# Two key halves of a row of heads folded into one VectorE pass for the softmax maxima

## What was changed

For a row of scores, max(q.k0, q.k1) = relu(q.(k0 - k1)) + q.k1, where k0 and k1 are the two halves of the keys. The kernel makes k0 - k1 once, stores it as a third half of the keys in DRAM and loads it with each group's keys. In five of eight quads of slots per half group (one quad: two key halves for two sides), side 0 has a "difference" slot and a "sum" slot in place of two plain ones: TensorE makes q.(k0 - k1) in the first, ScalarE takes its positive part into SBUF (`fold`, between the two exponentials of a step), and VectorE adds the sum slot's scores from PSUM and takes the maximum in one tensor_tensor_reduce. Such a quad has three VectorE passes instead of four, and one more ScalarE pass. The first group stays as it was. The fifth slot goes from steps 3 and 11 to steps 5 and 13, so that a quad falls into one step and a transpose is the third slot of its step, behind the value product. VectorE's loop over the groups is unrolled.

```diff
@@ -36,6 +36,9 @@
 assert len(PERIOD) % MAX_BANKS == 0
+FOLDED = (0, 1, 3, 5, 6)
+KEYS = S + HALF
+LOWEST = -3.0e38
 BIG = 1e6
...
@@ -110,6 +113,9 @@
         hT = r3[:].rearrange("p (k n) -> p k n", k=KC)
+        k_less = wgu_flat[:, 512:1024]
+        k_less_parts = r1[:, 7168:8192].rearrange("p (a n) -> p a n", a=PARTS)
+        above = r1[:, 7168:8192].rearrange("p (b n) -> p b n", b=2)
         ov = r1[:, 8192:9216].rearrange("p (b n) -> p b n", b=2)
         vg = r1[:, 9216:9728].rearrange("p (b t n) -> p b t n", b=2, t=TT)
@@ -226,13 +234,43 @@
             return side, pair // TT, (pair // 2) % (TT // 2), pair % 2
-        block = ctx.enter_context(nc.Block())
+        def role(first, kind, u):
+            if kind != "unit":
+                return "transpose"
+            u = u % HALF_UNITS
+            if first or u % 2 or u // 4 not in FOLDED:
+                return "unit"
+            return "sum" if u // 2 % 2 else "difference"
         def slots_before(g, n):
...
                 return n - (n > 2)
             return g * len(PERIOD) + (n - 1)
+        in_period = [sum(role(False, *PERIOD[m]) == "difference" for m in range(n)) for n in range(len(PERIOD) + 1)]
+        def differences_before(g, n):
+            if isinstance(g, int) and g == 0:
+                return 0
+            return (g - 1) * in_period[-1] + in_period[n]
+        def reads_before(g, n):
+            if isinstance(g, int) and g == 0:
+                return slots_before(g, n)
+            return g * (len(PERIOD) - in_period[-1]) + (in_period[-1] + n - 1 - in_period[n])
+        def step_slots(s):
+            first = LEAD + 4 * s + (s > 5) + (s > 13)
+            return [divmod(n, len(PERIOD)) for n in range(first, first + 4 + (s % 8 == 5))]
+        assert step_slots(15)[-1] == (1, LEAD - 1)
+        block = ctx.enter_context(nc.Block())
         @block.sync
@@ -301,6 +339,10 @@
                     sp.dma_start(dst, parts_st[r, n % 2]).then_inc(parts_out[n % 2], 16)
+                if n == 2:
+                    sp.wait_ge(k_less_low, 1)
+                    sp.dma_start(k_parts_d[:, :, S:KEYS].rearrange("a p n -> p a n"), k_less_parts)\
+                        .then_inc(k_less_out, 16)
...
@@ -607,6 +652,10 @@
                 if 1 <= n <= FIRST_UNITS:
                     cast_parts(n - 1)
+                if n == 2:
+                    act.wait_ge(k_less_ready, 1)
+                    nc.scalar.activation(k_less_parts[:, 0, :].bitcast(f32r), k_less, ACT.Copy)\
+                        .then_inc(k_less_high, 1)
                 if n >= FIRST_UNITS:
                     cast_parts(n)
@@ -630,7 +679,22 @@
                 nc.scalar.activation(ov[:, half, :], ps[:, 4, :], ACT.Copy).then_inc(o_read, 1)
-            def group(g, first=False):
+            def fold(g, n):
+                k = in_period[n]
+                act.wait_ge(max_slot, slots_before(g, n) + 1)
+                if not (isinstance(g, int) and g == 1 and k < 2):
+                    act.wait_ge(max_read, reads_before(*last_sum(g, k)) + 1)
+                nc.scalar.activation(above[:, k % 2, :], ps[:, 5 + n % MAX_BANKS, :], ACT.Relu)\
+                    .then_inc(above_ready, 1)
+            sum_slots = [n for n in range(len(PERIOD)) if role(False, *PERIOD[n]) == "sum"]
+            def last_sum(g, k):
+                return (g, sum_slots[k - 2]) if k >= 2 else (g - 1, sum_slots[k - 2])
+            def group(g, first=False, last=False):
                 for s in range(16):
                     for i in range(2):
@@ -640,14 +704,20 @@
                                              ps[:, 2 * i:2 * i + 2, :].rearrange("p b n -> p (b n)"),
                                              ACT.Exp, scale=DH ** -0.5).then_inc(probs_ready, 1)
+                        if i == 0:
+                            for ahead, n in step_slots(s):
+                                if last and ahead or role(first and not ahead, *PERIOD[n]) != "difference":
+                                    continue
+                                fold(g + ahead, n)
                     if s == 0 and not first:
                         read_o(g - 1, 1)
...
             group(0, first=True)
-            with act.Fori(0, NKV - 1) as i:
+            with act.Fori(0, NKV - 2) as i:
                 group(i + 1)
+            group(NKV - 1, last=True)
             read_o(NKV - 1, 1)
@@ -823,6 +893,11 @@
                 V.copy_predicated(v, q_mask[n % 2].bitcast(i32), za).then_inc(clean_ready, 1)
+            def k_less_off():
+                dve.wait_ge(k_less_high, 1)
+                V.tensor_tensor(k_less_parts[:, 1, :], k_less, k_less_parts[:, 0, :], ALU.subtract)\
+                    .then_inc(k_less_low, 1)
             def high_off(n):
                 dve.wait_ge(high_ready, n + 1)
@@ -861,15 +936,26 @@
                     if first and (kind, u) == ("transpose", 1):
                         continue
+                    part = role(first, kind, u)
+                    if part == "difference":
+                        continue
                     dve.wait_ge(max_slot, slots_before(g, n) + 1)
                     bank = ps[:, 5 + n % MAX_BANKS, :]
...
                         side, h, t, kh = max_unit(u)
                         slot = ((2 * side + h) * (TT // 2) + t) * 2 + kh
-                        V.reduce_max(mxh[:, half, slot:slot + 1], bank, AX).then_inc(max_read, 1)
+                        if part == "sum":
+                            k = differences_before(g, n)
+                            dve.wait_ge(above_ready, k)
+                            r = above[:, (k - 1) % 2, :]
+                            V.tensor_tensor_reduce(out=r, in0=bank, in1=r, scale=1.0, scalar=LOWEST, op0=ALU.add,
+                                                   op1=ALU.max, accum_out=mxh[:, half, slot:slot + 1])\
+                                .then_inc(max_read, 1)
+                        else:
+                            V.reduce_max(mxh[:, half, slot:slot + 1], bank, AX).then_inc(max_read, 1)
                         if u == HALF_UNITS - 1:
-                            dve.wait_ge(max_read, slots_before(g, n) + 1)
+                            dve.wait_ge(max_read, reads_before(g, n) + 1)
                             split_max(g, half)
                     else:
...
@@ -910,6 +1000,11 @@
                 start_unit(n, n - 1 if n > 0 else None)
+                if n == 1:
+                    dve.wait_ge(clean_ready, 2)
+                    V.tensor_tensor(k_less, zq[0], zq[1], ALU.subtract).then_inc(k_less_ready, 1)
+                if n == 3:
+                    k_less_off()
             high_off(FIRST_UNITS - 1)
@@ -931,7 +1026,7 @@
             period(1, divisors=(0,), wait_sent=False)
-            with dve.Fori(2, NKV) as g:
+            for g in range(2, NKV):
                 period(g)
@@ -1223,10 +1318,16 @@
                         continue
-                    if not first:
-                        pe.wait_ge(max_read, slots_before(g, n) + (1 - MAX_BANKS))
-                    elif n >= MAX_BANKS:
-                        pe.wait_ge(max_read, slots_before(g, n - MAX_BANKS) + (n != 5))
+                    m = n - MAX_BANKS
+                    gm, m = (g, m) if m >= 0 else (g - 1, m + len(PERIOD))
+                    first_m = first or isinstance(gm, int) and gm == 0
+                    if not first or n >= MAX_BANKS:
+                        if first and n == 5:
+                            pe.wait_ge(max_read, 2)
+                        elif role(first_m, *PERIOD[m]) == "difference":
+                            pe.wait_ge(above_ready, differences_before(gm, m) + 1)
+                        else:
+                            pe.wait_ge(max_read, reads_before(gm, m) + 1)
                     bank = ps[:, 5 + n % MAX_BANKS, :]
                     if kind == "unit":
@@ -1236,8 +1337,8 @@
                                 pe.wait_ge(k_in[par], in_ring(g, par))
                         r = slice(side * SIDE, side * SIDE + SROWS)
-                        T.matmul(bank, q_ring[r, par, half, h, t * P:(t + 1) * P],
-                                 k_ring[r, par, kh * HALF:(kh + 1) * HALF],
+                        keys = S if role(first, kind, u) == "difference" else kh * HALF
+                        T.matmul(bank, q_ring[r, par, half, h, t * P:(t + 1) * P], k_ring[r, par, keys:keys + HALF],
                                  start=True, stop=True).then_inc(max_slot, 1)
                     else:
@@ -1300,7 +1401,7 @@
                         pv(g - 1, 1 - par, 15)
                     slots(2)
-                    if s % 8 == 3:
+                    if s % 8 == 5:
                         slots(1)
                 slots(len(PERIOD) - done)
```

(18 more changed lines are left out.)

## The program it belongs to

```python
h = layernorm(x) * (1 + ca) + sa                       # 1024 tokens x 512
q, k, v = bitnet_linear(h, ...)                        # sign weights, a scale per column
# 32 query heads of 16 columns, 8 groups of 4 heads share a key head and a value head
scores = einsum('bhqd,bhkd->bhqk', q, k) / sqrt(16)    # 1024 x 1024 per head
attn = softmax(scores, axis=-1)                        # needs a maximum over all 1024 keys per query
out = einsum('bhqk,bhkd->bhqd', attn, v)
x = x + ga * bitnet_linear(out, o_weight, o_scale)
x = x + gb * moe(layernorm(x) * (1 + cb) + sb)         # 16 experts, top 2, and a shared expert
```

## Baseline

| | before |
|---|---|
| median of 3 runs | 749.74 us (749.02 to 751.73) |
| profiled execution, its own time | 753.56 us |
| its span | 751.8 us |
| TensorE / VectorE / ScalarE busy, whole span | 670.3 / 504.7 / 357.9 us |
| window 300 to 340 us (inside attention): TensorE / VectorE / ScalarE busy | 37.60 / 36.27 / 28.33 us |
| row maximum of one slot (L870), back to back | four in 2.48 us, 0.62 us each |
| ScalarE copy of a 128x512 PSUM bank (L631) | 598 ns |

### One profiled run, no edit

The page is one execution under the profiler, slowest core; times in us unless marked ns, Lnnn a source line. Parts: engine busy times, 40 slices in busy tenths (PEclk is TensorE's granted clock), DMA queues, the critical chain, the costliest instruction groups (busy, mean ns, idle before and its releaser), DMA issues.

```text
span 751.8 us, 10935 instructions
## 1 busy us (share of the span) xinstructions
PE 670.3 (89%) x3189; PEld 316.6 (42%) x3189; DVE 504.7 (67%) x1000; ACT 357.9 (48%) x456; POOL 182.6 (24%) x245
## 2 busy tenths in 40 slices
PE   3898888999999999999998798995899999999991
PEld 2443443333333333333333232232564467667540
DVE  6664896899999999999997694069342235455253
ACT  2652115767677776776765567703510023333220
POOL 1024444122222420413213011045207100000073
PEclk9999896999999999999999899997779999999996
DMA  8655125317132261323229100151204325555273
GB/s 324 282 149 142 45 71 202 109 27 222 45 72 79 53 210 35 65 78 72 74 74 297 43 23 18 43 237 57 112 1 177 103 81 160 166 168 151 88 220 114
DMA packets 44589, 88.10 MB, mean 117 GB/s; under 512 B 16848, under 2 KB 17488, under 8 KB 42896
## 3 DMA queue, kind: packets, MB, share of 16 engines
q1 hardware_dynamic: 21872, 42.84, 17.7%
q0 software_dynamic: 18224, 36.74, 16.7%
q10 hardware_dynamic: 4464, 8.13, 3.1%
HBM read 55.28 MB, written 32.11 MB: 116 GB/s over the span
## 4 chain that ended last, share of the span: by engine, by line
PE 62%; DVE 18%; DMA 7%; issue 6%; POOL 3%; ACT 2%; SPq 1%; DVEq 0%; POOLq 0%; ACTq 0%
PE ps L1117 24%; PE ps L1273 15%; PE ps L1239 14%; DVE mxh L870 13%; PE ps L1434 4%; DMA rt<-o_d 3%; DMA sgu_sb<-in_wqkv 2%; POOL wgu_sb L547 2%; PE ps L1408 2%; DMA o_d<-r 1%; PE ps L1428 1%; PE ps L1259 1%; DVE tmp L961 1%; DMA wgu_sb<-moe_d,pos 1%; DMA r<-inv_d 0%
## 5 line engine op out<-in xcount | busy, mean ns | idle before, releaser
L870 DVE TENSOR_REDUCE mxh<-ps 128x1 f32<-128x512 f32 x512 | 319.4, 681 | 44.4 <-PE ps L1239 40.0
L640 ACT ACTIVATE rx<-ps 128x1024 f32<-128x1024 f32 x256 | 247.8, 1021 | 115.1 <-PE ps L1259 114.5
L1239 PE MATMUL ps<-k_ring,q_ring 48*128 48x512 f32 x512 | 184.8, 485 | 20.2 <-DVE mxh L870 11.1
L1239 PEld LDWEIGHTS ps<-k_ring,q_ring 48*128 48x128 f32 x512 | 74.7, 188 | 189.5 <-DVE mxh L870 181.5
L1273 PE MATMUL ps<-rx,r 128*32 128x512 f32 x1024 | 142.2, 617 | 0.8 <-ACT rx L640 0.7
L1117 PE MATMUL ps<-r,sgu_sb 128*128 128x512 f32 x208 | 96.9, 626 | 2.0 <-ACT r L667 2.0
L1259 PE MATMUL ps<-q_ring,k_ring 50*128 50x512 f32 x512 | 93.4, 416 | 3.0 <-issue 1.6
L400 POOL DMA_DIRECT2D q_ring<-rt x32 | 18.6, 586 | 197.3 <-DVE rt L902 197.3
L1117 PEld LDWEIGHTS ps<-r,sgu_sb 128*128 128x128 f32 x208 | 41.3, 202 | 52.9 <-issue 50.5
L1117 PE MATMUL ps<-wgu_sb,r 128*128 x248 | 59.0, 381 | 1.4 <-issue 1.4
L1060 DVE TENSOR_SCALAR r<-ps,mcol 128x128 f32<-128x128 f32 x124 | 42.3, 403 | 26.6 <-PE ps L1408 26.6
(11 more groups left out here) (179 smaller groups left out, 538.6 us busy)
## 6 DMA issues: line engine op xcount, KB each, us to landing
r<-rows_d SPq DMA_DIRECT2D x31, 256.0 KB, 3.2
moe_d<-r ACTq DMA_DIRECT2D x31, 256.0 KB, 3.1
rows_d<-c_bc POOLq DMA_DIRECT2D x3, 2560.0 KB, 12.0
wgu_sb<-in_wmod SPq DMA_DIRECT2D x1, 4096.0 KB, 25.0
q_parts_d<-wgu_sb SPq DMA_DIRECT2D x16, 256.0 KB, 3.2
q_ring<-q_parts_d POOLq DMA_DIRECT2D x32, 128.0 KB, 3.2
o_d<-r SPq DMA_DIRECT2D x16, 256.0 KB, 2.0
r<-in_wd SPq DMA_DIRECT2D x1, 4096.0 KB, 12.8
```

The source lines that it names most:

```text
L640: nc.scalar.activation(probs[:, (2 * s + i) % 4, :], ps[:, 2 * i:2 * i + 2, :].rearrange("p b n -> p (b n)"), ACT.Exp, scale=DH ** -0.5).t ...
L870: V.reduce_max(mxh[:, half, slot:slot + 1], bank, AX).then_inc(max_read, 1)
L1239: T.matmul(bank, q_ring[r, par, half, h, t * P:(t + 1) * P], k_ring[r, par, kh * HALF:(kh + 1) * HALF], start=True, stop=True).then_inc(ma ...
```

## Measured

Run time went down by 0.73%.

The changed kernel takes 746.78 us (median of 20 runs, 741.04 to 754.59) beside 751.76 us for the kernel before in the same runs: ratio 0.9927, 95% interval 0.9904 to 0.9951, some 5.5 us faster by the ratio, which leaves out the executions of a second, slower state of the chip; the medians lie 5.0 us apart. The forecast was 744.5 us. The profiled execution fell from 753.56 to 745.29 us, its span from 751.83 to 743.56 us.

The account below looks back on a forecast made before the run. The prediction took a 2.70 us loop of waits through TensorE's order, not VectorE's passes, to bound a plain attention step. Its terms, -10 + 3 + 2, gave about -5 us: 744.5 us, from 735 to 754.

Parts of the forecast that it names:

- dropped passes would not shorten a plain step: Attention loop, folded steps: expected to stay near 2.70 us, or lose a little to the two-operand pass.
- a loop: Chain of waits through TensorE's order in an attention step: closes at 2.70 us, while VectorE's four passes need only 2.48.
- the passes been the limit: VectorE as limit of the attention loop: ten passes fewer in seven groups, 0.62 us each, would return 43 us.
- the irregular places: Fifth slot and transpose in attention: about 0.4 left of 1.09 us, 0.7 us in about 14 half groups, 10 us won.
- The cost terms: Two losses set against the gain: 3 us for the two-operand pass and 2 us for making k0 - k1.
- The two-operand pass: VectorE's pass in folded steps: some 0.05 us longer than the maximum, 3 us lost in 70 passes.
- Making k0 - k1: Making the key difference before attention: adds 2 us.
- The way to slower: Folded steps: a delayed exponential holds back the next score product, 0.2 us in 70 steps, 14 us, 759 us; slower 0.14.

## Looking back

### Why the prediction was right

**The main cause.** The gain comes from the one VectorE pass that the fold drops just ahead of each transpose, two a group, and not from VectorE's shorter work elsewhere. A half group (eight steps, from one transpose to the next) took 22.76 us in the kernel before, 22.60 with VectorE's loop unrolled and nothing else, 22.36 with the moved fifth slot as well, and 21.92 with the fold at the one place ahead of each transpose, 2 folds a group in place of 10. That one fold took the kernel from 750.63 us to 746.07, a ratio to before of 0.9927, the same as the whole change. The unrolled loop and the moved slot together, without a fold, gave 0.9980 (0.9947 to 1.0013), nothing clear of noise. All 16 possible folds a group gave 747.73 us (0.9947). The eight further folds of the change buy nothing. A single fold at another place was not run; that the place counts is read from the chain of waits, where 0.43 of the 0.44 us are won between the last maximum ahead of the split and the next third slot.

**That dropped passes would not shorten a plain step** was right. The forecast rested on a loop: the read of a step's third slot frees the bank of the next step's second slot, behind which, in TensorE's order, stand the value product and the next third slot; 2.70 us, while VectorE needed 2.48. In the changed kernel a folded step takes 2.71 us, and VectorE idles 0.63 us ahead of each sum pass (the one pass left of a folded pair), as much as the dropped pass took. Had the passes been the limit, ten fewer of 0.62 us in seven groups were 43 us; 5.5 came. The Trainium skill (Perfetto Trace Analysis, section "Identifying the Most-Contended Engine") advises to optimize first the engine with the highest occupancy, and to judge TensorE's headroom not by its busy matmuls but, among others, by the busy share of its weight loads. From 300 to 340 us in the kernel before that points to VectorE, busy 36.27 of 40 us (weight loads 14.71); the trace shows that its load was not what set the pace of a plain step.

**That the gain would come at the irregular places, 0.7 us in about 14 half groups,** was right in size: what a half group has beyond eight steps of 2.70 us fell from 1.16 us to 0.39, and 0.4 had been forecast. The forecast gave it to the moved slot and the slack of skipped slots together; the runs put 0.24 on the move, 0.44 on the one skipped slot ahead of the transpose, a loss of 0.07 on the other folds (22.60, 22.36, 21.92, 21.99), and 0.16 on the unrolled loop, which the forecast did not count: that the sum met the 0.4 so closely is in part luck. The move is worth its 0.24 only in unrolled code: alone, with VectorE's loop kept, it gave 0.07 us and no time that can be measured.

**Not foreseen: the unrolled loop.** The forecast left it out. Unrolling alone gives 0.16 us a half group and a ratio of 0.9962 (0.9930 to 0.9994). The trace of before had shown the loop's cost, in half groups of 22.6 and 22.9 us by turns.

**The cost terms were too dear.** The two-operand pass was to be 0.05 us longer than a maximum, 3 us in all; it measured 692 beside 683 ns, and the further folds cost about 0.07 us in 14 half groups, 1.0 us. Making k0 - k1 was to cost 2 us, with no row behind the figure; the first exponential starts at 114.1 us after and 114.7 before, and at 112.6 to 117.7 in the profiles of the other runs, so a cost of that size cannot be read.

**Not foreseen: a stall that took part of it back.** Two half groups run beside 5 MB of loads for the later layers. They took 54.2 us before and 58.3 after, 4.1 us lost of some 11 won elsewhere in attention. An estimate from the starts of the value products puts some 3 of the 4.1 us on TensorE's clock: at its lower level (granted clock 0.50), right behind waits of TensorE, one step took 3.43 us in the kernel before (420.15 to 423.58), and three took 4.28, 4.17 and 3.88 us in the changed one (400.12 to 404.40, 412.95 to 417.12 to 421.00), where a plain step takes 2.70 and one with a transpose 3.02 (307.57 to 310.59). The folds are not what lengthens the stall: above two regular half groups it is 8.7 us in the kernel before, 14.3 in the changed one, but also 13.9 with the loop unrolled alone and 13.6 with the slot moved as well and no fold. Why stays open. Moving 2 MB of these loads away shortened the two half groups by 3.5 us but not the kernel beyond its uncertainty. So the net of -5.5 us came close to the forecast -5 partly by luck, because two errors offset each other: costs that did not come and a stall that was not counted.

**The way to slower** was that an exponential, held up by the fold, delays the next scores and so TensorE's order, 14 us. The delay is there, 0.33 us in a folded step, but it ends (at 301.07) before the wait of TensorE for the sum pass does (at 301.73), so it costs nothing. Even with a fold in every step the half group stayed at 21.99 us, so ScalarE's third pass does not set the pace either.

### What to carry to other kernels

When two engines are coupled through a ring of banks and one of them works in a fixed order, add the pieces of the chain around one step before counting an engine's passes: here 0.69 + 0.04 + 0.50 + 1.00 + 0.47 us set the step, and an engine with 92% busy time had 0.22 us to spare. Look then at the steps that break the pattern, where a small chain (a split, a transpose) stands between full passes: taking one pass away just there gave 4.6 us, nearly the whole gain. If a change brings much extra work, try its smallest part at that place first; two folds a group did what ten did.

### What the runs showed of the hardware

- A step can stay at 2.70 to 2.71 us while VectorE's work in it falls by a fifth (2.71 - 0.73 = 1.98 us in place of 2.48) and ScalarE's grows by 0.59 us: busy time moved by more than 30 us on each of two engines and the span by 8.3.
- The loop on VectorE cost 0.3 us in every second half group (22.93 and 22.6 by turns); unrolled, all ahead of the loads were 22.6 us.
- The same store of 256 KB took from 5.8 us until the next issue (the kernel before) to 14.1 us (the changed kernel) in seven profiles, each beside the same loads. From this store to that of the reciprocals it was 23.8 to 25.4 us in the three kernels with the smaller key loads and 27.0 to 27.9 in the four with the larger ones.
- Behind waits of 4.6 to 7.1 us TensorE ran at a granted clock of 0.50, and a value product of eight matmuls took 1.8 to 1.9 us in place of 1.06.
